# Experts with stationary weight blocks, and attention one expert ahead of the feed-forward part

### Which function is being tuned?

```python
def _encoder_layer(x, iw, ib, ow, ob, l1w, l1b, l2w, l2b, n1w, n1b, n2w, n2b):
    b, s, d = x.shape                      # d = 256, 16 heads of 16, hidden 1024
    qkv = x @ iw.T + ib
    q, k, v = (rs(q), rs(k), rs(v))        # split, heads apart
    scores = jnp.einsum('bhqd,bhkd->bhqk', q, k) / scale
    attn = jax.nn.softmax(scores, axis=-1)
    o = jnp.einsum('bhqk,bhkd->bhqd', attn, v).transpose(0, 2, 1, 3).reshape(b, s, d)
    o = o @ ow.T + ob
    x = _layernorm(x + o, n1w, n1b)
    ff = jax.nn.relu(x @ l1w.T + l1b) @ l2w.T + l2b
    return _layernorm(x + ff, n2w, n2b)
...
gate_weights = softmax(gate_logits); mask = top 2 of 4 per token
h = h + jnp.einsum('be,ebsd->bsd', gate_weights * mask, expert_outs)
```

### What does the change do?

The up product of the experts and their query and key projections now take the 128x128 weight block as the stationary operand and move the 72 tokens, so the results have features on partitions and need no copy and transpose. The down product keeps the hidden block stationary, but its 256 columns are made in two halves of 128, and the halves alternate with the up blocks of the same expert, three blocks behind. Attention runs one expert further ahead: scores of n + 1 = e + 2 and V of n + 1 fall into the turn of e, a turn opens with the probabilities of n times V, and the last two down blocks of an expert are made in the next turn. Keys of experts 1 to 3 are expanded by GpSimd from a ScalarE copy. The relu is ScalarE's alone. Two sums that TensorE made with the identity (the base of the output, the last expert's residual after attention) are made by VectorE.

```diff
-            def project_qk(e):
+            def project_qk(e, first=0, stop=2 * C):
                 wait_weight(f"e{e}_qkv")
-                project(qk_banks(e)[0][0:T, :], xt, f"e{e}_qkv", 3 * D, slice(0, 2 * D)).then_inc(eqk_full, 1)
+                for j in range(first, stop):
+                    is_q, c = divmod(j, C)
+                    o = [k_place, q_place][is_q](e)[:, T * c:T * (c + 1)]
+                    f = D * (1 - is_q) + P * c
+                    for k in range(C):
+                        last = nc.tensor.matmul(o, weight(f"e{e}_qkv", k, 3 * D, slice(f, f + P)), xt[:, k],
+                                                start=k == 0, stop=k == C - 1)
...
             def project_v(e):
+                pe.wait_ge(o_ready, IMG * e)
                 project(a_bank[2][0:T, 0:D], xt, f"e{e}_qkv", 3 * D, slice(2 * D, 3 * D)).then_inc(ev_full, 1)
...
+            def up_down(e, j, d=None, i=None):
...
+                for k in range(C):
+                    pe.wait_ge(x1_ready, C * e + k + 1)
+                    product = nc.tensor.matmul(up_place(j), weight(f"e{e}_up", k, FF, slice(P * j, P * (j + 1))), x1[:, k],
+                                               start=k == 0, stop=k == C - 1)
+                    if k == C - 1:
+                        product.then_inc(eup_full, 1)
+                    if i is not None:
+                        down(d, i, k)
...
+            def down(e, j, c):
+                f = slice(P * c, P * (c + 1))
...
+                pe.wait_ge(relu_ready, FB * e + j + 1)
+                product = nc.tensor.matmul(o[:, f], hid[:, j], weight(f"e{e}_down", j, D, f),
+                                           start=j == 0 and c == 0 and not last, stop=j == FB - 1 and c == C - 1)
...
             for e in range(EXPERTS):
                 n = e + 1
...
+                if n < EXPERTS:
+                    probs_values(n)
+                if e:
+                    up_down(e, 0, e - 1, FB - 2)
+                    up_down(e, 1, e - 1, FB - 1)
+                else:
+                    up(e, 0)
+                    up(e, 1)
+                if n + 1 < EXPERTS:
+                    scores(n + 1)
+                up(e, 2)
+                if n < EXPERTS:
+                    transpose_out(n)
+                up_down(e, 3, e, 0)
+                if n + 1 < EXPERTS:
+                    project_v(n + 1)
+                up_down(e, 4, e, 1)
+                if n < EXPERTS:
+                    project_out(n)
+                up_down(e, 5, e, 2)
...
+                up_down(e, 6, e, 3)
...
+                if n + 1 < EXPERTS:
+                    transpose_probs(n + 1)
+                up_down(e, 7, e, 4)
+                for c in range(C):
+                    down(e, 5, c)
+                if n < EXPERTS:
+                    transpose_z1(n)
...
         @block.scalar
...
             for e in range(EXPERTS):
                 n = e + 1
+                relu(e, 0)
+                if e == 0:
+                    keys(3)
+                relu(e, 1)
+                if e == 0:
+                    queries(3)
+                relu(e, 2)
                 if n < EXPERTS:
+                    outputs_t(n)
+                relu(e, 3)
+                if n + 1 < EXPERTS:
+                    exponentials(n + 1)
+                    copy_v(n + 1)
+                relu(e, 4)
...
         @block.vector
...
             for e in range(EXPERTS):
                 n = e + 1
                 if n < EXPERTS:
                     normalise_out(n)
+                if e:
+                    ffn_norm(e - 1)
...
                 if n + 1 < EXPERTS:
                     shift_scores(n + 1)
-                accumulate(e)
+                if e:
+                    accumulate(e - 1)
+                if n < EXPERTS:
+                    attn_norm(n)
+                    attn_normalised(n)
...
+                if n + 1 < EXPERTS:
+                    values(n + 1)
+                    sums(n + 1)
```

More of the change, by code:

```diff
@@ L259, in build_tower @@
         xt3 = part(P, C * IMG, STACK, TOK)
-        kx = part(P, C, HB, T)
+        kx = [part(P, C, HB, T) for _ in range(EXPERTS - 1)]
         v_stack = part(STACK * TOK, IMG, D)
@@ L293, in build_tower @@
         x_ob = early_part(EXPERTS, D)
-        x1_b = late_part(D)
+        x1_b = [late_part(D) for _ in range(2)]
+        kx.append(late_part(C, HB, T, partitions=P))
+        kt = late_part(EXPERTS, C, T, partitions=P)
         attn_sum = late_part(D)
@@ L361, in build_tower @@
             sem(n) for n in ("attn_full", "z1_ready", "z1_t_full", "x1_ready", "x1_b_ready"))
-        eup_full, eup_copied, eup_t_full, relu_act, relu_dve = (
-            sem(n) for n in ("eup_full", "eup_copied", "eup_t_full", "relu_act", "relu_dve"))
+        eup_full, relu_ready = sem("eup_full"), sem("relu_ready")
         gain2_gated, ffn_full, ffn_taken, ffn_centred, acc_ready, out_dma = (
@@ L379, in ident, with k_place, q_place, up_place @@
             return kc[r.start:r.stop, K_IDENT + r.start:K_IDENT + r.start + n]
[L381 to L389, removed]
+        def k_place(e):
+            return [a_bank[3], f_bank[1], f_bank[2], a_bank[4]][e][:, 0:C * T]
+        def q_place(e):
+            return a_bank[1][:, 0:C * T] if e == 0 else [f_bank[1], f_bank[2], a_bank[4]][e - 1][:, C * T:2 * C * T]
+        def up_place(j):
+            return [f_bank[0], f_bank[2]][j % 2][:, 0:T]
+        def down_place(e):
+            return (f_bank[1] if e + 1 < EXPERTS else a_bank[2])[0:T, 0:D]
         ffn_bank = [f_bank[1], a_bank[0], f_bank[2], f_bank[0]]
@@ L421, in build_tower @@
         rstd_of_norm = [1, 3, 4, 5, 6]
+        first_root = rstd_of_norm[-1] + 1
+        rstd_of_attn = [first_root + n for n in (0, 1, 3, 5)]
+        rstd_of_ffn = [first_root + n for n in (2, 4, 6, 7)]
         @block.sync
@@ L504, in _, with keys, residual1, gain2_gate @@
                 nc.gpsimd.tensor_tensor(x_ob[:, e], z[:], out_b[:, e], ALU.add).then_inc(x_ob_ready, 1)
-            root()
-            for e in range(EXPERTS):
+            def keys(e):
+                pool.wait_ge(k_copied, e)
+                for c in range(C):
+                    nc.gpsimd.tensor_tensor(kx[e][:, c], kt[:, e, c].unsqueeze(1).to_broadcast([P, HB, T]),
+                                            kc[:, K_HALF:K_STACK].unsqueeze(2).to_broadcast([P, HB, T]), ALU.mult
+                                            ).then_inc(k_ready, 1)
+            def residual1(e):
                 pool.wait_ge(z1_ready, e + 1)
-                nc.gpsimd.tensor_tensor(x1_b, z[:], gain1[:, e], ALU.mult).then_inc(x1_gained, 1)
+                nc.gpsimd.tensor_tensor(x1_b[e % 2], z[:], gain1[:, e], ALU.mult).then_inc(x1_gained, 1)
                 pool.wait_ge(x1_gained, e + 1)
                 pool.wait_ge(bias1_ready, 1)
-                nc.gpsimd.tensor_tensor(x1_b, x1_b, bias1[:, e], ALU.add).then_inc(x1_b_ready, 1)
+                nc.gpsimd.tensor_tensor(x1_b[e % 2], x1_b[e % 2], bias1[:, e], ALU.add).then_inc(x1_b_ready, 1)
+            def gain2_gate(e):
                 pool.wait_ge(gate_ready, 1)
@@ L517, in _ @@
                                         ).then_inc(gain2_gated, 1)
-                if e + 1 < EXPERTS:
-                    root()
-                root(1)
+            keys(1)
+            root()
+            keys(2)
+            residual1(0)
+            keys(3)
+            gain2_gate(0)
+            root()
+            residual1(1)
+            gain2_gate(1)
+            for e in range(EXPERTS - 2):
+                root(1)
+                root()
+                residual1(e + 2)
+                gain2_gate(e + 2)
+            root(1)
+            root(1)
         @block.tensor
@@ L842, in scores @@
                 else:
-                    pe.wait_ge(attn_taken, e)
+                    pe.wait_ge(scores_in, e)
+                if e == 2:
+                    pe.wait_ge(k_copied, 3)
+                    pe.wait_ge(q_ready, C * EXPERTS)
                 pe.wait_ge(k_ready, C * (e + 1))
@@ L883, in transpose_out @@
                 for c in range(C):
-                    last = nc.tensor.transpose(a_bank[3][:, PADDED * c:PADDED * (c + 1)], on[:, P * c:P * (c + 1)],
+                    last = nc.tensor.transpose(a_bank[1][:, PADDED * c:PADDED * (c + 1)], on[:, P * c:P * (c + 1)],
                                                ident(slice(0, PADDED), PADDED))
@@ L889, in project_out @@
                 wait_weight(f"e{e}_out")
-                o, last = a_bank[4][0:T, 0:D], e == EXPERTS - 1
-                if last:
-                    nc.tensor.matmul(o, ident(tokens, T), x_ob[:, e], start=True, stop=False)
+                o = a_bank[0][0:T, 0:D]
                 for k in range(C):
@@ L896, in project_out @@
                     product = nc.tensor.matmul(o, ot[:, k], weight(f"e{e}_out", k, D, slice(0, D)),
-                                               start=k == 0 and not last, stop=k == C - 1)
```

(202 more changed lines are left out.)

148 lines of the change are left out of this document (30 added, 118 removed).

### What did one profiled run look like?

How to read it: one execution, slowest core, us unless ns; L and a number is a source line. 1 busy time by engine, 2 the same in 40 slices (tenths; PEclk the granted TensorE clock), 3 DMA queues, 4 the chain that set the end, 5 groups by cost and what they waited for, 6 DMA issues and landing times.

```text
span 142.8 us, 2661 instructions; the slowest of 8 cores (141.3 to 142.8 us)
## 1 busy us (share of the span) xinstructions
PE 131.4 (92%) x1025; PEld 93.4 (65%) x1025; DVE 75.1 (53%) x210; ACT 44.8 (31%) x119; POOL 29.3 (21%) x47
## 2 busy tenths in 40 slices
PE   7999788999999998899998988899999999999980
PEld 7886467888898866698896744328564764653440
DVE  0003463402554667395927579754279759935513
ACT  3001720645441140211001254346154532812320
POOL 8101200100100001138208100510018015201701
PEclk9999999999999999999999999999999999999999
DMA  3999999999999999999999960100011001000000
GB/s 84 214 283 312 333 294 328 313 340 314 314 329 330 289 207 164 206 385 366 281 338 308 345 264 39 45 17 0 0 33 36 0 21 41 0 5 0 0 0 21
DMA packets 7245, 25.69 MB, mean 180 GB/s; under 512 B 1317, under 2 KB 2553, under 8 KB 5881
## 3 DMA queue, kind: packets, MB, share of 16 engines
q1 hardware_dynamic: 6944, 25.25, 58.1%
q10 hardware_dynamic: 290, 0.28, 0.6%
HBM read 24.79 MB, written 0.07 MB: 174 GB/s over the span
## 4 chain that ended last, share of the span: by engine, by line
PE 63%; DVE 16%; issue 9%; DMA 5%; POOL 4%; ACT 1%; POOLq 0%; SPq 0%; DVEq 0%; ACTq 0%
PE a_bank L532 5%; PE f_bank L684 5%; PE f_bank L532 5%; DMA w<-in_weights 5%; PE f_bank L912 5%; PE f_bank L545 5%; PE f_bank L929 4%; DVE h L1341 3%; POOL rstd L465 2%; PE a_bank L702 2%; PE a_bank L651 2%; PE s_bank L896 2%; PE a_bank L877 2%; DVE stats L1232 2%; PE f_bank L644 2%
## 5 line engine op out<-in xcount | busy, mean ns | idle before, releaser
L465 POOL TENSOR_TENSOR rstd<-var_eps,minus_half 72x1 f32<-72x1 f32 x14 | 8.2, 588 | 102.0 <-DVE var_eps L1234 92.3
L545 PE MATMUL f_bank<-zeros 128*128 128x128 f32 x118 | 17.8, 306 | 1.3 <-DVE zeros L1269 1.1
L545 PEld LDWEIGHTS f_bank<-zeros 128*128 128x128 f32 x118 | 16.5, 217 | 2.5 <-DVE zeros L1269 1.1
L929 PE MATMUL f_bank<-w,hid 128*72 128x256 f32 x64 | 15.5, 382 | 0.0
L532 PE MATMUL a_bank<-w,xt 128*72 128x256 f32 (+1 forms) x36 | 11.0, 428 | 0.5 <-ACT xt L1077 0.5
L912 PE MATMUL f_bank<-w,x 128*72 128x512 f32 x24 | 11.0, 597 | 0.2 <-ACT x L1149 0.2
L929 PEld LDWEIGHTS f_bank<-w,hid 128*72 128x72 f32 x64 | 8.6, 143 | 3.8
L684 PEld LDWEIGHTS f_bank<-xt,w 128*128 128x128 f32 x72 | 9.8, 191 | 1.1
L684 PE MATMUL f_bank<-xt,w 128*128 128x72 f32 x72 | 9.5, 268 | 0.0
L1232 DVE BATCH_NORM_STATS2 stats<-a_bank 72x6 f32<-72x256 f32 x3 | 1.3, 428 | 12.5 <-PE a_bank L651 7.6
L532 PEld LDWEIGHTS a_bank<-w,xt 128*72 128x72 f32 x36 | 4.8, 143 | 3.5 <-issue 1.8
(11 more groups left out here) (249 smaller groups left out, 257.2 us busy)
## 6 DMA issues: line engine op xcount, KB each, us to landing
w<-in_weights SPq DMA_DIRECT2D x10, 1024.0 KB, 26.4
w<-in_weights SPq DMA_DIRECT2D x6, 768.0 KB, 24.7
w<-in_weights SPq DMA_DIRECT2D x8, 512.0 KB, 18.4
w<-in_weights SPq DMA_DIRECT2D x12, 256.0 KB, 18.0
w<-in_residuals SPq DMA_DIRECT2D x1, 1440.0 KB
w<-w SPq DMA_DIRECT2D x18, 36.0 KB
scratch<-in_patches ACTq DMA_DIRECT2D x1, 216.0 KB, 5.4
kc<-in_constants SPq DMA_DIRECT2D x1, 211.0 KB, 9.9
```

What stands on the lines that cost most here:

```text
L465: nc.gpsimd.tensor_tensor(rstd[:, n:n + 1], var_eps[:, n:n + 1], minus_half[:], ALU.pow).then_inc(rstd_ready, 1)
L545: nc.tensor.matmul(o[:, 0:P], zeros[:], zeros[:], start=True, stop=True)
L929: product = nc.tensor.matmul(o, hid[:, k], weight(f"e{e}_down", k, D, slice(0, D)), start=k == 0 and not last, stop=k == FB - 1)
```

### How long did it take before?

| | before |
| --- | --- |
| time, median of 3 runs | 145.26 us (144.93 to 148.56) |
| the profiled execution: its time, its span | 145.12 us, 142.8 us |
| TensorE matmul busy, whole span | 131.4 us (92%) |
| VectorE, ScalarE, GpSimd busy | 75.1, 44.8, 29.3 us |
| TensorE busy from 110.80 to 123.90 us (a second expert's turn) | 12.75 of 13.10 us |
| TensorE busy from 130.60 to 138.60 us (the last feed-forward part) | 8.00 of 8.00 us |
| granted TensorE clock | 0.998 to 1.0 on all cores |

### What happened to the run time?

Change in run time: +3.2%.

The kernel became slower. It takes 149.89 us (median of 4 runs, 148.81 to 151.09) against 145.09 us (median of 4); the ratio is 1.032, with a 95% interval of 1.029 to 1.034. The prediction was 143.6 us. The profiled execution took 151.09 us, above that median, but the mean clocks of its cores (0.941 to 0.965) are close to those of the other executions (0.947 to 0.972), so its rows are read here. Its slowest core is core 2, with a span of 148.2 us.

The account below looks back on a forecast made before the run. It took TensorE as the bound before and V's copies as the new path: opening at 94.4 us, two turns of 13.1, then 8.7 and 7.6, last product at 136.9 instead of 138.6, 1.7 us saved. Forecast 143.6 us, range 141.0 to 146.2.

Parts of the forecast that it names:

- the path of V's copies: First two turns: V copied 6.4 us in, 6.0 us to stacking, 0.7 us stacking, so no turn under 13.1 us.
- some 3 us of idle TensorE: Ahead of the first turn: TensorE was forecast to stand idle some 3 us before the turn opens at about 94.4 us.
- first turn opens at 94.4 us: Start of the expert turns: the first probabilities times V was forecast to begin at about 94.4 us.
- first turn 13.1 us: First expert turn: length forecast at 13.1 us, set by V's copies whatever TensorE saves; the next opens at 107.6 us.
- second turn 13.1 us: Second expert turn: length forecast at 13.1 us, set by V's copies; the third opens at 120.6 us.
- third turn 8.7 us: Third expert turn: without V behind it, forecast to gain from TensorE's thinner work and take 8.7 us.
- last part 7.6 us: Last expert turn: without V behind it, forecast at 7.6 us, so the last product ends at about 136.9 us.
- the sum of the small products: TensorE, one expert: sixteen up blocks and sixteen half down products estimated at about 6.6 us, against 7.0 us before.
- tail unchanged: After the last product: the rest of the kernel was forecast to take as long as before.
- the saving of 6 to 8 us: TensorE over four experts: thinner work forecast to save 6 to 8 us, most of it not reaching the end.
- The way named for a slower result: VectorE and ScalarE queues, alternating two experts' small steps, delay V's copy: about 147.5 us; chance 0.12 slower by over 2%.
- forecast at 6.3 to 6.5: Within a turn: the next expert's V was forecast to be copied after the exponentials, about 6.3 to 6.5 us in.

### Why was the prediction wrong: the wait for V was priced, the clock behind it was not?

**The main cause.** The change put V's copies on the path: six DMA issues of about 0.71 us one after the other on SyncE's queue and 2 us for the last to land. TensorE stands idle for them ahead of the first three turns (a turn is the stretch of one expert), which takes away what its thinner work had saved; and idle pieces bring its clock from 2.4 to 1.2 GHz, for 10 and 7 us on the slowest core. The runs price both. With the idle pieces of TensorE around and in the first turn and ahead of the two next turns filled by products of zeros, the clock stayed up and the kernel took 146.4 us instead of 149.9: about 3.5 us are the clock's (3.2 us if each is set against the kernel before as timed beside it, 4.8 and 1.6 us above it), and the filled time still holds about 1 us in which fillings ran past the moment V was ready. With four of V's six copies left out and fewer fillings, it took 139.8 us: another 6.6 us are the wait for V, that 1 us included. That kernel computes other values by the same instructions, so it is a price and no design. Without fillings, leaving the four copies out took 6.5 us off (149.9 to 143.4). The kernel before takes 145.1 us.

**Which step failed.** The prediction said that the path of V's copies would set the first two turns at 13.1 us "whatever TensorE saves", with some 3 us of idle TensorE ahead of the first, and then priced all of TensorE's work at the rate of the rows of before, that is, at a clock of 1.0. That second part was the miss. It forecast the idle time and gave it no consequence; the clock stood in none of its terms. Against its figures, the slowest core of the kernel after showed:

- first turn opens at 94.4 us: 94.33 us. Right.
- first turn 13.1 us: 16.83 us, at a mean clock of 0.73. With the idle pieces filled it was 14.25 us, of which about 0.7 us ran over in the filling at its end.
- second turn 13.1 us: 12.78 us, at 0.99. Right, and it is the turn in which only V's wait acts.
- third turn 8.7 us: 12.14 us, at 0.73; filled, 8.98 us. The other seven cores lost about 1.5 us less here.
- last part 7.6 us: 8.06 us, at 1.00. A miss of 0.5 us in the sum of the small products.
- tail unchanged: 4.1 us from the end of TensorE's work at 144.1 to the end of the span, 4.2 us before.

The misses of the first and third turns, 3.7 and 3.4 us, are nearly all of the 7.2 us by which that core's last product ended later than forecast (144.1 against 136.9 us).

The clock is not the whole miss of the time. With it kept up the kernel took 146.4 us, still 2.8 us above the forecast of 143.6 and 1.6 us above the kernel before. About 1 us of that is fillings that ran over; the first turn was some 0.5 us longer than forecast without them, because V of expert 2 was copied that much later, and the last part was 0.5 us longer. A slip without effect: 94.4 and 13.1 add up to 107.5, not 107.6.

**What held.** The sum for the small products was sized well: an up block and a half down product, forecast at 0.415 us, took 0.40 us in alternation at full clock. A turn in which V came early took 10.7 us, with TensorE busy in all of it, where a turn of the kernel before took 13.1. Of the saving of 6 to 8 us, 5.1 us are shown: the gain with the wait shortened and the idle pieces filled; the fillings are in that time. The way named for a slower result was that the queues of VectorE and ScalarE would hold V's copy back by 2 us more per turn; it isn't what happened. The copy of V for expert 2 ended 7.0 us into the first turn of the filled kernel, forecast at 6.3 to 6.5, and that for expert 3 6.2 us into the second. Without fillings the first of them ended 9.9 us into the turn, but there ScalarE had stood idle for 0.84 us waiting for TensorE, which was at the lower clock.

**The rival.** That the new stream, with more weight loads and on all cores at once, draws the clock down by its load, is excluded for this kernel: with products of zeros added, TensorE was busy for 14.23 of 14.25 us in the first turn and all cores kept a mean clock of 0.997 or more. The fillings multiply zeros, so this says nothing of a denser stream of real data; the real stream was in it whole. What the falls follow is idle TensorE. The Trainium skill's page "TensorE: Matmul & The Clock Gate", section "What's actually happening", says that the clock is gated by recent activity, with 1.2 GHz for the idle state and 2.4 GHz for the busy one. The trace agrees: 0.50 and 1.00 are the two levels that the windows show, and each fall came in or after idle time.

**Where filling the waits alone missed.** Ten fillings ahead of each wait removed the fall of the third turn, but the time stayed at 149.4 us. On four of eight cores of the profiled execution the clock fell in the first turn, after an idle piece of about 1.2 us ahead of the scores of expert 2 that the fillings had left open. The time is that of the slowest of eight cores, so one core with a fall is enough to keep it long. It need not be the clock: one core without a fall was as long as the longest with one (145.2 against 145.3 us), because its first turn started about 3 us later.

### What carries over to other kernels?

When a change thins the work of TensorE, look for what will now be waited for, and price the wait twice: the idle time, and the work behind it at the lower clock (here 0.40 us became 0.76 us for the same pair of products, for 7 to 10 us on the slowest core). Follow a buffer that goes through DMA from its copy to its reader in whole: here 6.0 us, free in the kernel before, where 6.5 to 7.9 us lay between the copy and the stacking and TensorE worked through them, and the largest term once TensorE had to wait for it. And test a suspected fall of the clock by filling every idle piece of the stretch, not only the largest, and read all cores, since one late core sets the time of all.

### What did the runs show of the hardware that was not expected?

- Idle pieces that look alike didn't do alike. On the slowest core of the kernel after, TensorE stood idle before the second turn from 109.8 to 111.2 us and the clock stayed at 1.00; it stood idle from 121.9 to 123.9 us and the clock fell. In the kernel with the three waits filled, four cores fell after the small piece between 95 and 100 us and four did not, with the same program.
- The fall lasts long after work is back. It came at about 93 us, TensorE worked again from 94.3 us with pauses, and the clock was back at 1.00 only in the window from 104 us. In the third turn of the same core TensorE was busy in every window from 124 us on, and the clock stayed at 0.50 until the window from 130 us; on the seven other cores it was back after 3 to 4 us.
- Of the 6.0 us from V's copy to its stacking, 3.9 us are the first five issues of the six transfers of 36 KB, and 1.99 us pass from the start of the sixth issue to the landing of its data. With four of the six left out, the time fell by 6.5 us (149.9 to 143.4). The Trainium skill's page "DMA: Bandwidth & Descriptors", section "Issuing engines are not separate DMA queues", says that issuing from several engines saves only the issue time, usually small beside the transfer. In this trace it is not small: the five issues take about twice as long as the landing. By that rule a second queue could help here; it wasn't tried.
